# Final stage of a gated two-layer block: expert sums shared out among VectorE, ScalarE and GpSimd, the gate's bias and maximum moved, the normalisation fused

## The chip, the cores and the metric

The kernel runs on one core of one Trainium2 chip. The metric is the device time of one execution in microseconds. Shorter is better. The names used here are TensorE (PE; its weight loads are PEld), VectorE (DVE), ScalarE (ACT), GpSimd (POOL) and SyncE (SP, which here only issues DMAs).

## What is computed

The reference is a stack of cross-attention, a mixture of experts, a second cross-attention and a second mixture of experts. The change touches the last stage alone, which is the end of the second cross-attention and the whole second mixture, for 4 batches of 512 rows of 256 numbers:

```python
out = out @ w_out                       # (4, 512, 512) @ (512, 256)
att = layer_norm(out, out_gamma)
x = x + tanh(g_xattn[1]) * att
xn = layernorm(x)
probs = softmax(xn @ Wg + bg)           # 256 columns
idx = argmax(probs); p = probs[idx]; e_idx = idx % 8
h = relu(einsum('bsd,edf->besf', xn, We) + be)   # 8 experts, 256 x 256 each
x = x + tanh(g_ffn[1]) * (h of expert e_idx) * p
```

All eight experts are computed for every row, and a one-hot row `hot` chooses among them. As the largest probability is exp(0)/total, p is 1/total.

## The kernel before

The kernel is seven stages, one after the other, each with its own block and a barrier behind it. The last, `stage_final`, handles one batch per round, b = 0 to 3. A batch is QT = 4 tiles of 128 rows, s = 0 to 3. Each engine's program is written out by hand, and semaphores alone order the engines among each other. fp32 products are made of three products of a high and a low part (`product3`), so each split of an operand needs a copy on ScalarE (`..._hi`) and a subtraction on VectorE or GpSimd (`..._lo`).

TensorE's order in round b is: `experts(b, 0)` (24 matmuls of 512 columns into the four PSUM buffers `ex`, two experts in each), `project(b+1)` (48 matmuls of 256 columns into `tp`), four transposes of `hot` into `lg`, eight matmuls that fetch the chosen expert's bias (`be_rows`, L2513), `experts(b, 1)`, `experts(b, 2)`, `turn(b+1)` (eight transposes), `experts(b, 3)`, `gates(b+1)` (24 matmuls of 256 columns into `lg`). Each `experts` waits, buffer by buffer, until VectorE has read the previous tile's expert sums (`ex_read`).

VectorE's order in round b is: the logits with their bias (L2600), their maximum (L2603, L2604), after ScalarE's Exp the `max` and `max_index` of the probabilities (L2607, L2610), the one-hot row (L2614) and the weight (L2616, L2617). Then come the four tiles. For each of them it does eight multiply-adds out of PSUM, one per expert (L2629, L2626), then the bias row (L2633), the rectification and weight (L2634) and the sum with x (L2635). Between the tiles it does `residual(b+1)` (the layer norm of the projection, its gamma, the sum with x; L151, L161, L166, L2583), `normalise(b+1)` and `rows_low(b+1)`.

ScalarE makes the high parts, the Exp (L2552), the square roots (L175) and the copies of `hot_t` and `be_rows`. GpSimd adds the two halves of the attention's output, `ot` and `ot2` (L2417, 128x2048), and subtracts for `ot_lo` (L2420, 128x2048). SP issues the loads in a written order. The third and fourth pieces of the weights wait until a raw buffer is free (L2431).

Of the kernel before, what the change touches and what calls it, by code (L numbers as in the profile page):

```python
# [15 lines left out]
F32 = mybir.dt.float32  # L16
# [8 lines left out]
P = 128  # L25
B, S, D, CTX = 4, 512, 256, 1024
N = B * S
KC = D // P
# [2329 lines left out]
def stage_final(nc, x2s, o1s, wo, out_gamma, gates, gate2, wg, bg, we, be, out):  # L2358


    with Space(nc, "f") as sp:
# [3 lines left out]
        w_raw = [sp.sb(f"w_raw{i}", [P, EW]) for i in range(2)]  # L2365
        w_hi, w_lo = sp.sb("w_hi", [P, WN], F32R), sp.sb("w_lo", [P, WN], F32R)
        g_raw, tanh_g = sp.sb("g_raw", [P, 2]), sp.sb("tanh_g", [P, 2])
        gamma_row, bg_row, be_sb = sp.sb("gamma_row", [P, D]), sp.sb("bg_row", [P, D]), sp.sb("be_sb", [E, D])
# [5 lines left out]
        att, xn = sp.sb("att", [P, QT, D]), sp.sb("xn", [P, QT, D])  # L2374
        t_hi = [sp.sb(f"t_hi{i}", [P, KC, NT], F32R) for i in range(2)]
        t_lo = [sp.sb(f"t_lo{i}", [P, KC, NT], F32R) for i in range(2)]
        logits, probs = sp.sb("logits", [P, QT, D]), sp.sb("probs", [P, QT, D])
# [5 lines left out]
        acc, res = sp.sb("acc", [P, QT, D]), sp.sb("res", [P, QT, D])  # L2383
# [5 lines left out]
        w_loaded = [sp.sem(f"w_loaded{i}") for i in range(2)]  # L2389
        o_loaded = [sp.sem(f"o_loaded{i}") for i in range(2)]  # L2390
        w_hi_ready, w_ready, tanh_ready = sp.sem("w_hi_ready"), sp.sem("w_ready"), sp.sem("tanh_ready")
        o_whole = sp.sem("o_whole")
        o_hi_ready, o_ready, projected = (sp.sem(n) for n in ("o_hi_ready", "o_ready", "projected"))
        xn_ready, turned, t_hi_ready, t_ready = (sp.sem(n) for n in ("xn_ready", "turned", "t_hi_ready", "t_ready"))
        gated, max_ready, exped, hot_ready = (sp.sem(n) for n in ("gated", "max_ready", "exped", "hot_ready"))
        hot_turned, hot_moved, be_ready, be_moved = (sp.sem(n) for n in ("hot_turned", "hot_moved", "be_ready", "be_moved"))
        ex_full, ex_read, res_ready, stored, own = (sp.sem(n) for n in ("ex_full", "ex_read", "res_ready", "stored", "own"))

        WO, WG, WE = 0, OC * D, OC * D + KC * D
        pieces = [(WO, OC * D, wo.rearrange("(c p) n -> p c n", p=P), OC),  # L2400
                  (WG, KC * D, wg.rearrange("(c p) n -> p c n", p=P), KC)]
        for c in range(KC):
            pieces.append((WE + c * EW, EW, we[:, c * P:(c + 1) * P, :].rearrange("e p n -> p e n"), E))
# [3 lines left out]
        def _(pool):  # L2407
            pool.memset(eps[:], EPS).then_inc(made, 1)
            pool.memset(ident[:], 0.0).then_inc(made, 1)
# [4 lines left out]
                      allow_small_or_imprecise_dtypes=True).then_inc(made, 1)  # L2414
            for b in range(B):
# [8 lines left out]
        def _(sync):  # L2424
# [4 lines left out]
            for i, (at, n, src, c) in enumerate(pieces):  # L2429
                if i >= 2:  # L2430
                    sync.wait_ge(w_ready, i - 1)  # L2431
# [9 lines left out]
            for b in range(1, B):  # L2441
                if b >= 2:
                    sync.wait_ge(o_ready, b - 1)
# [252 lines left out]
```

## Time and profile before

| what | value |
|---|---|
| time before, median of 3 runs | 2509.79 us (2504.47 to 2513.53) |
| profiled execution | 2508.31 us, span 2506.6 us |
| final stage in the span | from 2268.7 to 2506.6 us, 237.9 us |
| busy over the whole span | PE 2169.0, DVE 1897.0, ACT 1507.6, POOL 332.2 us |
| TensorE clock granted, mean | 0.933 of full speed |

The profiled execution's own time stands 1.7 us above its span. This is what lies outside the first and last instruction. Positions such as 2319.06 are microseconds from the start of the span. The clock has two levels, 1.2 and 2.4 GHz, and is given as a share of the higher one. In a row of the timeline the first number is the start, the second the duration, and the bracket says how long the engine had been idle and what released it.

### The profile page before, as it was taken

How to read it: one execution, taken by the hardware profiler on the slowest of the kernel's cores; microseconds unless marked ns; L12 is line 12 of the kernel's file. 1: busy time of each engine (PE TensorE's matmuls, PEld its weight loads, DVE VectorE, ACT ScalarE, POOL GpSimd, SP SyncE). 2: the span in 40 equal slices, each digit the busy share in tenths (PEclk: the TensorE clock that was granted, in tenths of full speed). 3: DMA queues.
4: the chain of work that ended last, by engine and by line, in shares of the span. 5: the costliest groups of instructions: out<-in, count | busy, mean ns of one | idle time of the engine just before them, and what ended most of it. 6: DMA issues, size and time to landing. Idle time of an engine off the chain costs nothing. (4 is left out here: it accounts for less than half of the span.)

```text
span 2506.6 us, 46628 instructions
## 1 busy us (share of the span) xinstructions
PE 2169.0 (87%) x13540; PEld 1869.0 (75%) x13540; DVE 1897.0 (76%) x3480; ACT 1507.6 (60%) x2667; POOL 332.2 (13%) x401
## 2 busy tenths in 40 slices
PE   7599899899996857999999999968788889983787
PEld 6488687787785647999999999866667767772665
DVE  5799899899995566776777776724378888884887
ACT  3399799797993316666766666623267667762121
POOL 1230120200001001000100000022121111112200
PEclk9799999999998868999999999988889999996898
DMA  7621222212115735666666766645564444436100
GB/s 250 221 77 34 69 71 56 66 40 63 42 34 172 248 140 195 243 206 249 238 217 225 251 227 213 216 129 184 214 145 115 119 114 118 116 74 193 51 9 17
DMA packets 228495, 354.71 MB, mean 142 GB/s; under 512 B 79110, under 2 KB 137242, under 8 KB 228300
## 3 DMA queue, kind: packets, MB, share of 16 engines
q1 hardware_dynamic: 211388, 311.10, 38.7%
q0 software_dynamic: 9232, 28.83, 3.6%
q10 hardware_dynamic: 7680, 12.59, 2.1%
q8 instruction: 72, 1.18, 0.2%
q14 instruction: 123, 1.01, 0.1%
HBM read 271.47 MB, written 76.62 MB: 139 GB/s over the span
## 5 line engine op out<-in xcount | busy, mean ns | idle before, releaser
L954 DVE TENSOR_TENSOR a_pt_lo<-a_t,a_pt_hi 128x512 fp32r<-128x512 f32 x768 | 501.8, 685 | 77.3 <-ACT a_pt_hi L866 62.0
L866 ACT ACTIVATE a_pt_hi<-a_t 128x512 fp32r<-128x512 f32 x768 | 431.7, 597 | 185.4 <-PE a_t L788 150.1
L788 PE MATMUL a_t<-a_ident,a_p 128*128 128x128 f32 x3072 | 432.0, 279 | 29.0 <-DVE a_pt_lo L954 27.8
L859 ACT ACTIVATE a_p<-a_s,a_nmax 128x1024 f32<-128x1024 f32 x384 | 427.9, 1114 | 44.9 <-DVE a_nmax L946 35.1
L788 PEld LDWEIGHTS a_t<-a_ident,a_p 128*128 128x128 f32 x3072 | 359.1, 142 | 116.0 <-DVE a_pt_lo L954 44.7
L1895 DVE TENSOR_TENSOR e_w_lo<-e_raw,e_w_hi 128x1024 fp32r<-128x1024 f32 x276 | 323.3, 1221 | 52.6 <-ACT e_w_hi L1790 52.1
L801 PE MATMUL a_o<-a_pt_hi,a_vz 128*128 128x512 f32 x768 | 339.5, 442 | 7.7 <-issue 6.1
L946 DVE CUSTOM_DVE_ANT_0 a_s<-a_s,a_bias 128x1024 f32<-128x1024 f32 x256 | 313.0, 1223 | 4.2 <-PE a_s L777 2.6
L777 PE MATMUL a_s<-a_ks,a_qs 128*128 128x512 f32 x768 | 270.7, 408 | 44.4 <-DMA a_ks<-k0s 19.7
L802 PE MATMUL a_o<-a_pt_lo,a_vz 128*128 128x512 f32 x768 | 304.8, 397 | 0.0
L1790 ACT ACTIVATE e_w_hi<-e_raw 128x1024 fp32r<-128x1024 f32 x276 | 276.8, 1085 | 45.0 <-DMA e_raw<-in_L_ffn_W_dram 32.0
L1683 PE MATMUL e_l<-e_h_hi,e_w_hi 128*128 128x256 f32 x1024 | 286.6, 280 | 0.0
L1685 PE MATMUL e_l<-e_h_hi,e_w_lo 128*128 128x256 f32 x1024 | 285.2, 279 | 0.0
L1684 PE MATMUL e_l<-e_h_lo,e_w_hi 128*128 128x256 f32 x1024 | 284.9, 278 | 0.0
L777 PEld LDWEIGHTS a_s<-a_ks,a_qs 128*128 128x128 f32 x768 | 147.9, 194 | 82.7 <-POOL a_sel L643 20.1
L1685 PEld LDWEIGHTS e_l<-e_h_hi,e_w_lo 128*128 128x128 f32 x1024 | 192.5, 188 | 0.0
L1684 PEld LDWEIGHTS e_l<-e_h_lo,e_w_hi 128*128 128x128 f32 x1024 | 192.3, 188 | 0.0
L1683 PEld LDWEIGHTS e_l<-e_h_hi,e_w_hi 128*128 128x128 f32 x1024 | 192.2, 188 | 0.0
L946 DVE CUSTOM_DVE_ANT_0 a_s<-a_s,a_bias,a_sn 128x1024 f32<-128x1024 f32 x128 | 164.9, 1288 | 26.1 <-PE a_s L779 19.4
L801 PEld LDWEIGHTS a_o<-a_pt_hi,a_vz 128*128 128x128 f32 x768 | 146.9, 191 | 38.0 <-issue 18.6
L802 PEld LDWEIGHTS a_o<-a_pt_lo,a_vz 128*128 128x128 f32 x768 | 147.6, 192 | 15.1
L1826 ACT ACTIVATE e_g<-e_l,e_b_t 128x256 f32<-128x256 f32 x128 | 62.4, 488 | 159.5 <-PE e_l L1685 109.8
(378 smaller groups left out, 4120.2 us busy)
## 6 DMA issues: line engine op xcount, KB each, us to landing
e_raw<-in_L_ffn_W_dram SPq DMA_DIRECT2D x276, 512.0 KB, 5.6
a_ks<-k1s SPq DMA_DIRECT2D x64, 256.0 KB
a_ks<-k0s SPq DMA_DIRECT2D x192, 64.0 KB
k1s<-r_k_hi SPq DMA_DIRECT2D x8, 1024.0 KB, 4.3
k1s<-r_k_lo SPq DMA_DIRECT2D x8, 1024.0 KB, 7.0
v1s<-g_v_st SPq DMA_DIRECT2D x8, 1024.0 KB, 5.3
a_qs<-q1s SPq DMA_DIRECT2D x64, 128.0 KB
a_kl<-k1s SPq DMA_DIRECT2D x32, 256.0 KB
```

What stands on the lines that cost most here:

```text
L777: ins = pe.matmul(out, qs[i][:, t * P:(t + 1) * P], ks[i][:, at], start=True, stop=stacked)
L788: ins = pe.transpose(t_ps[t % 2][:, u * P:(u + 1) * P], p[j % NP][:, u, t * P:(t + 1) * P], ident[:])
L801: pe.matmul(o_ps[:], vz[i][:, t, e, :], pt_hi[t % NB4][:], start=first, stop=False)
L802: pe.matmul(o_ps[:], vz[i][:, t, e, :], pt_lo[t % NB4][:], start=False, stop=last).then_inc(weighed.sem, 1)
L859: act.activation(p[j % NP][:, t, :], s_ps[t % 2][:], ACT.Exp, bias=nmax[:, jb, t:t + 1], scale=-1.0, accum_out=sums[:, jb, t:t + 1]).then_ ...
L866: act.activation(pt_hi[t % NB4][:], t_ps[t % 2][:], ACT.Copy).then_inc(hi_moved.sem, 1)
L946: dve.tensor_tensor_reduce(s_ps[t % 2][:], s_ps[t % 2][:], bias[:, t if per_query else 0, :], 1.0, sn[:, jb, t:t + 1] if null else BIG, AL ...
L954: dve.tensor_tensor(pt_lo[t % NB4][:], t_ps[t % 2][:], pt_hi[t % NB4][:].bitcast(F32), ALU.subtract).then_inc(lo_moved.sem, 1)
L1683: pe.matmul(out, s_hi, m_hi, start=first, stop=False, skip_group_check=True)
L1684: pe.matmul(out, s_hi, m_lo, start=False, stop=False, skip_group_check=True)
L1685: return pe.matmul(out, s_lo, m_hi, start=False, stop=last, skip_group_check=True)
L1895: dve.tensor_tensor(w_lo[:, q, :], raw[q % RING][:], w_hi[:, q, :].bitcast(F32), ALU.subtract).then_inc(split.sem, 1)
```

## The change

- Expert sums: VectorE multiplies and adds experts 0 to 3 only (`accumulate`). ScalarE copies experts 4 to 7 out of PSUM, each scaled by its column of `hot`, into `part` (`parts`). GpSimd adds the four, and the bias row, in three instructions per tile (`total_of`: 128x512, 128x256, 128x256). VectorE adds the two sums (`merge`).
- ScalarE rectifies and weights each tile (`rectify`). One VectorE instruction per batch (`finish`, 128x1024) multiplies by the gate and adds x, after the next batch's first tile has been summed.
- Gate bias: two more matmuls per tile with a row of ones (K = 1) in `gates`. L2600 goes.
- The maximum and its index are taken by `max` and `max_index` straight from the logits in PSUM, ahead of the Exp and no longer behind it. L2603 goes.
- `residual`: (src - mean) * gamma in one instruction per tile out of PSUM, then times `scale` (1/deviation times the gate) plus x in one per tile. L166 goes, and L2583 becomes four.
- Start: every piece of the weights has a raw buffer of its own, so no load of weights waits. The attention's output is loaded first, and batch 0's `ot` is added, copied and subtracted in four slices, with the additions shared by VectorE and GpSimd.
- GpSimd's order in round b is: `low(b+1)`, `total_of(b,0)`, `add(b+2)`, `total_of(b,1)` to `total_of(b,3)`.

```diff
@@ gpsimd
+            def total_of(b, s):
+                n = QT * b + s
+                mine = part[s % 2]
+                pool.wait_ge(part_ready, EH * n + EH)
+                pool.tensor_tensor(mine[:, 0:2, :], mine[:, 0:2, :], mine[:, 2:4, :], ALU.add).then_inc(sum_made, 1)
+                pool.wait_ge(sum_made, 2 * n + 1)
+                pool.tensor_tensor(mine[:, 0, :], mine[:, 0, :], mine[:, 1, :], ALU.add).then_inc(sum_made, 1)
+                pool.wait_ge(sum_made, 2 * n + 2)
+                pool.wait_ge(be_moved, 2 * b + s // 2 + 1)
+                pool.tensor_tensor(mine[:, 0, :], mine[:, 0, :], be_rows[:, s, :], ALU.add).then_inc(summed, 1)
...
+            for c in range(OF, OC):
+                pool.tensor_tensor(ot[0][:, c, :], ot[0][:, c, :], ot2[0][:, c, :], ALU.add).then_inc(o_whole, 1)
...
+            add(1)
             for b in range(B):
+                if b + 1 < B:
+                    low(b + 1)
+                total_of(b, 0)
+                if b + 2 < B:
+                    add(b + 2)
+                for s in range(1, QT):
+                    total_of(b, s)
@@ sync
+            load_o(0)
+            load_w(0)
+            load_w(1)
...
+            load_w(2)
+            load_w(3)
+            sync.dma_start(xin[:, 0], x2s[0].rearrange("(s p) d -> p s d", p=P)).then_inc(x_loaded[0], 16)
@@ tensor
+                    pe.matmul(row, ones[:], bg_hi[:], start=False, stop=False)
+                    ins = pe.matmul(row, ones[:], bg_lo[:], start=False, stop=True)
                 ins.then_inc(gated, 1)
             def experts(b, s):
+                n = QT * b + s
                 for i in range(4):
+                    if n and i < 2:
+                        pe.wait_ge(ex_read, EH * (n - 1) + 2 * (i + 1))
+                    elif n:
+                        pe.wait_ge(part_ready, EH * (n - 1) + 2 * (i - 1))
@@ scalar
+            def parts(b, s):
+                n = QT * b + s
+                if n >= 2:
+                    act.wait_ge(merged, n - 1)
+                for e in range(EH):
+                    act.wait_ge(ex_full, 4 * n + 2 + e // 2 + 1)
+                    act.activation(part[s % 2][:, e, :], ex[2 + e // 2][:, e % 2, :], ACT.Copy,
+                                   scale=hot[:, s, EH + e:EH + e + 1]).then_inc(part_ready, 1)
+            def rectify(b, s):
+                act.wait_ge(merged, QT * b + s + 1)
+                act.wait_ge(weight_ready, b + 1)
+                if b:
+                    act.wait_ge(res_ready, b)
+                act.activation(rect[:, s, :], acc[:, s, :], ACT.Relu, scale=weight[:, s:s + 1]).then_inc(rect_ready, 1)
...
+                if b:
+                    rectify(b - 1, QT - 1)
+                act.wait_ge(hot_ready, b + 1)
+                parts(b, 0)
                 act.wait_ge(hot_turned, b + 1)
...
+                if more:
+                    norms[0].scalar(act, b + 1, eps[:])
+                parts(b, 1)
+                rectify(b, 0)
+                if more:
+                    norms[1].scalar(act, b + 1, eps[:])
+                parts(b, 2)
+                rectify(b, 1)
+                if more:
+                    turned_high(b + 1)
+                parts(b, 3)
+                rectify(b, 2)
+            rectify(B - 1, QT - 1)
@@ vector, residual(b)
+                for s in tiles:
+                    ins = dve.scalar_tensor_tensor(att[:, s, :], src[s], norm.mv[:, s, 0:1], gamma_row[:],
+                                                   ALU.subtract, ALU.mult)
+                dve.wait_ge(norm.roots_ready, b + 1)
+                steps.link(dve.reciprocal(norm.rstd[:], norm.dev[:]))
+                steps.link(dve.tensor_scalar(scale[:], norm.rstd[:], tanh_g[:, 0:1], None, ALU.mult))
                 dve.wait_ge(x_loaded[b], 16)
+                for s in tiles:
+                    ins = dve.scalar_tensor_tensor(xin[:, b, s, :], att[:, s, :], scale[:, s:s + 1], xin[:, b, s, :],
+                                                   ALU.mult, ALU.add)
@@ vector, the rounds
             for b in range(B):
+                more = b + 1 < B
+                choose(b)
                 if b:
+                    merge(b - 1, QT - 1)
+                accumulate(b, 0)
+                if b:
+                    finish(b - 1)
+                invert(b)
+                if more:
+                    residual(b + 1)
+                accumulate(b, 1)
+                merge(b, 0)
+                if more:
+                    normalise(b + 1)
+                accumulate(b, 2)
+                merge(b, 1)
+                if more:
+                    rows_low(b + 1)
+                accumulate(b, 3)
+                merge(b, 2)
+            merge(B - 1, QT - 1)
+            finish(B - 1)
```

`choose(b)` is four `max` out of `lg`, the negated maximum (`neg_max`, 128x4), four `max_index` out of `lg`, then the index's three small instructions and `hot`. The Exp waits for all of the `max_index` (`max_ready`), and the transposes of `hot` into `lg` wait for the Exp too (`exped`). `invert(b)` is the reciprocal of the total.

## Rows read from the trace of the kernel before

**Rows 1.** Start, four rounds: length, busy PE PEld DVE ACT POOL, clock, DMA, GB/s.
```profile
2268.70:2319.06 50.36, 14.16 (x81) 13.57 (x82) 22.06 (x39) 13.55 (x13) 13.34 (x7) 0.58 0.67 219
2319.06:2372.94 53.88, 40.15 (x190) 33.19 (x189) 48.27 (x98) 9.85 (x19) 14.65 (x4) 0.84 0.15 49
2372.94:2422.33 49.39, 40.62 (x194) 33.16 (x193) 41.15 (x99) 9.86 (x19) 4.59 (x1) 0.90 0.03 11
2422.33:2467.40 45.07, 39.28 (x196) 32.04 (x195) 38.02 (x100) 8.05 (x18) 0.00 (x0) 0.92 0.04 13
2467.40:2506.60 39.20, 26.86 (x97) 20.02 (x96) 27.04 (x66) 3.80 (x12) 0.00 (x0) 0.81 0.08 27
```

**Rows 2.** Timeline of the start: start us, us, what [idle before <-releaser].
```profile
2275.09 13.36 SPq L2432 DMA_DIRECT2D f_w_raw<-in_L_ffn_We_dram  x2
...
2293.54 1.92 ACT L2528 ACTIVATE f_w_hi<-f_w_raw 128x2048 fp32r<-128x2048 f32 x1 [5.54 <-DMA f_w_raw<-in_L_ffn_We_dram]
...
2297.70 1.42 DVE L151 BATCH_NORM_STATS2 f_norm_stats<-f_tp 128x6 f32<-128x256 f32 x4
...
2302.04 3.57 DVE L166 TENSOR_TENSOR f_att<-f_att,f_gamma_row 128x256 f32<-128x256 f32 x4
```

**Rows 3.** Chain that ended last, a round: start us, us, what.
```profile
2372.75 5.59 PE f_ex L105 x24
2378.34 5.70 PE f_tp L105 x48
2384.04 0.45 PE f_lg L2509 x4
...
2385.20 2.00 PE f_lg L2513 x8
...
2387.23 0.61 ACT f_be_rows L2560
...
2397.38 8.57 PE f_ex L105 x24
```

**Rows 4.** Timeline of TensorE at the last piece of the previous group.
```profile
2397.38 0.80 PE L105 MATMUL f_ex<-f_w_hi,f_t_hi 128*128 128x512 f32 x1 [4.39 <-DVE f_acc L2626]
```

**Rows 5.** Tile f_ex, VectorE's multiply-adds: ns min/median/max, first and last start.
```profile
L2626 DVE SCALAR_TENSOR_TENSOR f_acc<-f_ex,f_hot,f_acc x112: 483/484/486, 2330.4 to 2500.8; 128x256 f32<-128x256 f32 x112
```

**Rows 6.** Groups of VectorE's instructions by line in the final stage: busy us, mean ns.
```profile
L2607 DVE MAX8 f_top<-f_probs 128x8 f32<-128x256 f32 x16 | 6.9, 428 | 3.5 <-ACT f_probs L2552 2.7
L2583 DVE SCALAR_TENSOR_TENSOR f_xin<-f_att,f_tanh_g,f_xin 128x1024 f32<-128x1024 f32 x4 | 5.1, 1285 | 0.1
```

**Rows 7.** Timeline where VectorE and GpSimd work at the same time.
```profile
2353.15 4.02 DVE L2626 SCALAR_TENSOR_TENSOR f_acc<-f_ex,f_hot,f_acc 128x256 f32<-128x256 f32 x7
...
2356.18 4.58 POOL L2420 TENSOR_TENSOR f_ot_lo<-f_ot,f_ot_hi 128x2048 fp32r<-128x2048 f32 x1 [31.69 <-ACT f_ot_hi L2549]
...
2357.20 3.85 DVE L2633 TENSOR_TENSOR f_acc<-f_acc,f_be_rows 128x256 f32<-128x256 f32 x1
...
2360.72 4.68 POOL L2417 TENSOR_TENSOR f_ot<-f_ot,f_ot 128x2048 f32<-128x2048 f32 x1
2361.08 4.47 DVE L2634 TENSOR_SCALAR f_acc<-f_acc,f_weight 128x256 f32<-128x256 f32 x1
```

**Rows 8.** Groups of GpSimd and ScalarE over the whole span: busy us, mean ns.
```profile
L689 POOL TENSOR_TENSOR a_vz<-a_v_raw,a_vz 128x512 fp32r<-128x512 f32 x32 | 41.1, 1284 | 5.8 <-POOL a_vz L684 5.8
L689 POOL TENSOR_TENSOR a_vz<-a_v_raw,a_vz 128x128 fp32r<-128x128 f32 x64 | 27.5, 460 | 3.3 <-POOL a_vz L684 3.3
L2552 ACT ACT_TABLE_LOAD x4 | 5.1, 1283 | 0.1
L1810 ACT ACTIVATE e_x_hi<-e_tp 128x256 fp32r<-128x256 f32 x7 | 3.0, 430 | 0.0
```

**Rows 9.** Timeline of ScalarE, a square root for the next batch's norm.
```profile
2390.98 0.30 ACT L175 ACTIVATE f_norm_dev<-f_norm_mv,f_eps 128x4 f32<-128x4 f32 x1 [1.37 <-DVE f_norm_mv L154]
```

**Rows 10.** Timeline of the end of the stage.
```profile
2502.62 0.37 SPq L2448 DMA_DIRECT2D out_dram<-f_res  x1
```

More of the change, by code:

```diff
@@ new lines, in invert, with accumulate @@
+            def invert(b):
+                dve.wait_ge(exped, QT * b + QT)
+                if b:
+                    dve.wait_ge(rect_ready, QT * b)
+                dve.reciprocal(weight[:], total[:]).then_inc(weight_ready, 1)
+            def accumulate(b, s):
+                n = QT * b + s
+                if b:
+                    dve.wait_ge(rect_ready, n - QT + 1)
+                for e in range(EH):
+                    dve.wait_ge(ex_full, 4 * n + e // 2 + 1)
+                    if e:
+                        dve.wait_ge(ex_read, EH * n + e)
+                        ins = dve.scalar_tensor_tensor(acc[:, s, :], ex[e // 2][:, e % 2, :], hot[:, s, e:e + 1],
+                                                       acc[:, s, :], ALU.mult, ALU.add)
+                    else:
+                        ins = dve.tensor_scalar(acc[:, s, :], ex[0][:, 0, :], hot[:, s, 0:1], None, ALU.mult)
+                    ins.then_inc(ex_read, 1)
@@ new lines, in merge, with finish @@
+            def merge(b, s):
+                n = QT * b + s
+                dve.wait_ge(ex_read, EH * n + EH)
+                dve.wait_ge(summed, n + 1)
+                dve.tensor_tensor(acc[:, s, :], acc[:, s, :], part[s % 2][:, 0, :], ALU.add).then_inc(merged, 1)
+            def finish(b):
+                dve.wait_ge(rect_ready, QT * b + QT)
+                if b:
+                    dve.wait_ge(stored, 16 * b)
+                dve.scalar_tensor_tensor(res[:], rect[:], tanh_g[:, 1:2], xin[:, b], ALU.mult, ALU.add
+                                         ).then_inc(res_ready, 1)
@@ L2594, in _ @@
+            for i in range(1, len(pieces)):
+                weights_low(i)
+            dve.wait_ge(tanh_ready, 1)
             residual(0)
@@ L2596, in _ @@
             rows_low(0)
+            dve.wait_ge(made, 5)
             for b in range(B):
[L2598 to L2604 removed]
@@ L2642 @@
+                merge(b, 1)
+                if more:
+                    rows_low(b + 1)
[3 more added lines that the diff above has]
+            finish(B - 1)
 INPUTS = ["x", "ctx_1024", "mask_Bx1xSxS2_ik1", "mask_BxS2_bf1", "g_xattn", "g_ffn",
```

247 lines of the change are left out of this document (131 added, 116 removed).

## The prediction

> **What bounds the stage now.** I read the chain of waits first, then the busy time by stretch, then the timelines of the final stage. Only that stage is touched, so 2268.7 us of the span stay as they are and 237.9 us are in play. Split at the ends of `gates`, it has a start of 50.4 us, rounds of 53.9, 49.4 and 45.1, and a last stretch of 39.2 [rows 1]. The reader is to see that VectorE is busy for 38 to 48 us of each of the first three rounds and TensorE for 39 to 41. VectorE is the bound, and TensorE stands close behind it. Part of TensorE's time is lost to its own waits: the mean granted clock is 0.84 to 0.92 there [rows 1]. After it had waited 4.4 us for VectorE [rows 4], the next 24 expert matmuls took 8.57 us, against 5.59 for 24 that followed other work [rows 3]. So a wait of that size costs 3.0 us more behind it.
>
> **VectorE's new round.** It keeps 16 of 32 expert operations. Seven take 4.02 us [rows 7], 0.57 apart, with a little between groups 0.59: 9.4 us. Choosing is four maxima at 0.43 [rows 6], four index searches taken at the same price, and five small instructions of about 0.2 (an estimate; the trace has 0.30 for as small a one on ScalarE [rows 9]): 4.5 us. Out of PSUM a maximum may cost more. The multiply-add that reads PSUM takes 0.48 [rows 5], and 0.05 on eight operations is 0.4 us, which lies under `project` (below). Four merges at 0.46 are 1.8, `finish` is 1.3 [rows 6], the residual 5.8 (the 1.85 of its statistics, four products out of PSUM at 0.48, two small ones, four times a quarter of the 1.285 [rows 6] with a fixed part), the normalisation 3.9, the low parts 1.3, the reciprocal 0.2. That sums to 28 us, against some 45 before. VectorE's work no longer is the bound by itself.
>
> **TensorE's floor.** Four times 5.59 for the experts, 5.70 for the projection, 0.45 and 2.00 for the transposes and the bias rows [rows 3], 1.1 for `turn`, and 24 gate matmuls at 5.70/48 = 0.12, 2.85. The eight new bias matmuls are priced from the same row, 0.95, and up to twice that at the lower clock. Sum 35.5 us. Three rounds can't be shorter than 106 us. They were 148.3.
>
> **GpSimd.** 128x512 costs 1.28 us and 128x128 0.46 [rows 8], so 128x256 about 0.73. A `total_of` is 1.28 + 2 x 0.73 and handshakes, 2.8 us. Four of them with `low` 4.6 and `add` 4.6 [rows 7] make 20.4 us per round, up from 4.6 to 14.7 [rows 1]. It is idle half the time, but see what it does to VectorE. A VectorE instruction with both ends in SBUF stood still until GpSimd's 128x2048 was done, 3.85 and 4.47 us for two that take 0.43 and 0.35 elsewhere [rows 7]. One that takes an operand from PSUM never did: 112 lie between 483 and 486 ns [rows 5]. The two engines then take turns, one instruction each. In the new round `neg_max`, the index's small ones, `merge`, `scale`, the normalisation's products and perhaps the four residual sums and `finish` are of the first kind.
>
> The Trainium skill (SBUF — State Buffer, "Who interferes with whom") says that a VectorE instruction with two SBUF inputs waits for a GpSimd one that reads SBUF, and is held for all of it. The stalled L2633 agrees. No row here shows a `scalar_tensor_tensor` of two SBUF inputs beside GpSimd. By the rule it waits too, by its opcode (like L2626's) it would not.
>
> **A round, from G = the end of `gates(b)`.** TensorE does `experts(b,0)` until G+5.6 and `project(b+1)` until G+11.3. Meanwhile `low(b+1)` holds `neg_max` until about G+4.7, `hot` is ready at G+7.5, the Exp ends at G+8.9 (its table is loaded ahead, after the copy of `ot_hi`, as now), and `parts(b,0)` (four at 0.43 [rows 8], 0.40 apart) ends at G+11.0. All of this lies under the projection's 11.3, so this stall and the bias addition, the reduce and the Exp's wait that go count for nothing. If the cover were gone, the stall would cost 2.7. The transposes, the copy and the bias rows end at G+14.5, and `experts(b,1)` follows until G+20.1.
>
> ScalarE's first copy of `be_rows` ends at T = G+15.1 (0.61 [rows 3]). From here it decides. ScalarE's order puts the square root behind both copies, a table load of 1.28 [rows 8] and 0.30 [rows 9], so `scale` is wanted at T+2.4. GpSimd meanwhile adds the bias rows and begins `add(b+2)` at T+0.7, until T+5.3. `scale` stands still for 2.9 us. Then the four residual sums run into `total_of(b,1)` and take turns with its three instructions, 2.7 us more, 0 if such an instruction doesn't wait. The residual ends at T+9.7 = G+24.8 and not at G+19.2. Behind it on VectorE stands `accumulate(b,1)`, whose first two reads free a PSUM buffer for `experts(b,2)`: at G+26.0. TensorE has waited 5.9 us and pays the 3.0 of [rows 3, 4], so it ends at G+34.6. `turn` 1.1, `experts(b,3)` 5.6 and `gates` 3.8 give **G+45.2**. Where there is no `add(b+2)`, in round 2, `scale` and the sums are done before `total_of(b,1)` begins. TensorE waits under 1 us, and the round is 37, taken as 38. So the three rounds are 45.2 + 45.2 + 38 = 128.4 instead of 148.3, a gain of 19.9. Bounds: without any of these stalls 3 x 36.6 = 110, and if VectorE's 28 and GpSimd's 20.4 lay end to end, 48.4 each or 145.
>
> **The start.** The last piece of We was held 13.4 us in SP's queue and ended ScalarE's wait at 2293.54. The norm's statistics could begin at 2297.70 [rows 2]. Now nothing holds it. About 4.7 MB had come by 2286, near 300 GB/s, and with 5.1 MB ahead of its end it should land at about 2288. ScalarE's 1.92 and VectorE's 2.3 put the statistics at 2292.4, 5.3 earlier (3 to 7). The slices of `ot` and the projection are through by 2290 and don't decide. `add(1)` now falls on the residual or the norm: it stalled L166 by some 2.2 [rows 2], and here costs up to 4.6, taken as 4, while the fused residual saves 3.4 before the stall. The statistics-to-`turn` stretch is 0.5 longer, the bias matmuls at the lower clock 1.4. First choice at 2319.06 - 5.3 + 0.5 + 1.4 = 2315.7 (bounds 2311 and 2319).
>
> **The end.** The last stretch had 35.2 us from its choice to the store at 2502.62 [rows 10] and 4.0 after it. Now `experts(3,1)` begins at G+12 as before, takes 7.5 at the low clock, then 11.2: G+30.7. Behind it stand `parts` 0.9, `total_of` 2.8, `merge` 0.5, `rectify` 0.4 and `finish` 1.3: 36.7 us. So the hand-over through three engines costs 1.5 (0 to 3).
>
> **Sum.** 2315.7 + 128.4 + 36.7 + 4.0 = 2484.8 us of span, plus the 1.7 around it: 2486.5, say **2487**, against 2508.3 for the profiled run and a median 1.5 above that.
>
> **ScalarE** goes to some 21 us per round and hides under TensorE, if Relu needs no table of its own. Copy ran under both tables in use. No row shows a Relu. The Trainium skill (ScalarE: Activation LUTs, "Table sets: the hidden batching unit") says relu and copy are in every set. If it were otherwise, about four loads at 1.28 [rows 8] per round, one ahead of each second norm, would add near 5 per round, and the time would be about 2502.
>
> **Rivals, with chances.**
> - *Forecast*, 0.50: VectorE behind GpSimd in rounds 0 and 1, TensorE otherwise. 2476 to 2494.
> - *No stalls that matter*, 0.22: `add` and `total_of` fall beside PSUM work, or the residual sums don't wait. 2311 + 110 + 36 + 5.7 = 2463, and with one stall left 2470. For it: all stalls of before sat on a few instructions. Against it: `add(b+2)` is released by the very copy that stands before the square root.
> - *Turns everywhere*, 0.20: merges, norm products and `finish` wait too, TensorE stays at the lower clock more. 2318 + 138 + 38 + 5.7 = 2500; the Relu case has the same time and is in here.
> - *Slower*, 0.04, one mechanism, on the shared path of VectorE and GpSimd: VectorE and GpSimd strictly one after the other, 48.4 plus the 3.0 of a cold TensorE and the 2.2 of the square root's wait, 53.6 a round, 2316 + 161 + 37 + 5.7 = 2520. It decides above 52 us a round. The 112 undisturbed multiply-adds [rows 5] speak against it.
> - *No change*, 0.04: the same at 50 us a round, 2509.
>
> The range is 2466 to 2501; it leaves out the full gain and the last two. A measurement here tells 0.3%, 7.5 us, from no change. Faster 0.91, same 0.05, slower 0.04.
>
> **What would show it.** In the profile after, the three rounds near 45, 45, 38. `scale` with a duration near 3 us in rounds 0 and 1 and 0.2 in round 2. TensorE idle 4 to 6 us before `experts(b,2)`, released by VectorE. L2626's durations still 484. The first `max` at about 2316. Wrong, if the longest idle of TensorE ends on `part` or on `hot_t`, if VectorE's PSUM reads stretch, or if every `merge` shows a stall.

## The result and the profile after

| | before | after |
|---|---|---|
| time, median | 2504.47 us (2501.52 to 2513.53, 5 runs) | 2484.58 us (2479.26 to 2492.55, 5 runs) |
| ratio after to before, 95% interval | | 0.9907 (0.9889 to 0.9926) |
| profiled execution | 2508.31 us, span 2506.6 | 2484.58 us, span 2482.8 |
| stage's first load issued | 2268.7 | 2263.2 |
| stage's length | 237.9 us | 219.6 us |
| TensorE clock granted, mean | 0.933 | 0.936 |

The change is faster by 0.93%, and the forecast was 2487. The same kernel was run again later, beside other runs of before (median 2510.03): median 2487.43 (2473.49 to 2492.06, 6 runs), ratio 0.9912 (0.989 to 0.9934). Its profiled execution had a stage of 212.4 us, 7.2 shorter than in the table. It was the fastest of its six (2473.49 us, the others 2482.67 to 2492.06). Both are needed below.

Of the 23.8 us between the two profiled spans, 5.6 lie ahead of the stage, in code that is the same in both. Over the 14 profiled executions of this study this start of the stage lay between 2259.4 and 2277.0. It is therefore no effect of the change, and stage lengths are the fairer measure. They fell by 18.3 us, and in the repeat by 25.5. 21.8 had been forecast.

**By stretch.** These are the five stretches of the kernel after, split where each batch's first `max` begins, to be read against [rows 1]: length, busy PE PEld DVE ACT POOL, clock, DMA, GB/s.

```profile
2263.14:2312.97 49.83, 19.42 (x89) 16.67 (x90) 26.53 (x44) 13.93 (x16) 14.84 (x11) 0.57 0.68 232
2312.97:2360.56 47.59, 42.20 (x197) 34.20 (x197) 26.92 (x69) 17.62 (x38) 17.16 (x14) 0.87 0.12 43
2360.56:2405.26 44.70, 39.33 (x197) 32.10 (x197) 30.07 (x71) 17.80 (x39) 20.77 (x15) 0.92 0.04 12
2405.26:2444.46 39.20, 38.47 (x197) 31.68 (x197) 27.15 (x71) 16.12 (x38) 14.75 (x13) 0.96 0.04 15
2444.46:2482.80 38.34, 26.72 (x108) 20.68 (x108) 15.98 (x40) 12.09 (x33) 11.38 (x12) 0.86 0.08 28
```

VectorE went from 38 to 48 us per round to 27 to 30 (forecast 28). GpSimd stands at 15 to 21 (forecast 20.4 where it has both `low` and `add`). In round 2 TensorE works 38.5 of 39.2 us, so it alone is the bound there. In rounds 0 and 1 there are 5.4 us in which it does nothing.

**Where those 5.4 us are.** The timeline of round 0, to be read against [rows 4, 7]: start us, us, what, and in brackets the idle time before it with its releaser.

```profile
2331.63 4.61 POOL L2420 TENSOR_TENSOR f_ot<-f_ot,f_ot 128x2048 f32<-128x2048 f32 x1
2332.91 0.18 DVE L2686 RECIPROCAL f_norm_rstd<-f_norm_dev 128x4 f32<-128x4 f32 x1 [2.35 <-ACT f_norm_dev L175]
2333.13 3.14 DVE L2687 TENSOR_SCALAR f_scale<-f_norm_rstd,f_tanh_g 128x4 f32<-128x4 f32 x1
2336.30 3.14 DVE L2690 SCALAR_TENSOR_TENSOR f_xin<-f_att,f_scale,f_xin 128x256 f32<-128x256 f32 x4
2336.90 1.40 POOL L2431 TENSOR_TENSOR f_part<-f_part 128x512 f32<-128x512 f32 x1 [0.66 <-ACT f_part L2601]
...
2340.61 0.79 PE L105 MATMUL f_ex<-f_w_hi,f_t_hi 128*128 128x512 f32 x1 [4.66 <-DVE f_acc L2739]
...
2422.84 0.23 DVE L2687 TENSOR_SCALAR f_scale<-f_norm_rstd,f_tanh_g 128x4 f32<-128x4 f32 x1
```

This is the forecast chain, link by link. `add(2)` starts before `scale` (L2687), which stands for 3.14 us until the addition is over. In round 2, where there is no `add`, it takes 0.23. Not everything without a PSUM operand is held: the reciprocal just ahead (L2686) reads and writes SBUF, lies wholly inside the addition, and takes its usual 0.18 us. The four residual sums (L2690) then meet `total_of(0,1)` and take 3.14 us instead of 1.67. `accumulate(0,1)` comes late, and TensorE has waited 4.66 us. The chain that ended last shows the price behind the wait, as [rows 3] did for before. Here it is for round 1 (start us, us, what):

```profile
2377.60 0.31 ACT f_norm_dev L175
...
2378.14 3.13 DVE f_scale L2687
...
2381.70 2.75 DVE f_xin L2690 x3
...
2385.61 7.99 PE f_ex L105 x24
2393.59 0.87 PE f_tp L2519 x8
2394.47 5.61 PE f_ex L105 x24
```

24 expert matmuls took 7.99 us behind a wait of 4.65 and 5.61 where there was none. VectorE's multiply-adds out of PSUM stand beside all of GpSimd's work and are untouched by it, as in [rows 5]. The tile's row gives ns min/median/max:

```profile
L2739 DVE SCALAR_TENSOR_TENSOR f_acc<-f_ex,f_hot,f_acc x48: 482/483/486, 2317.5 to 2470.4; 128x256 f32<-128x256 f32 x48
```

**The start and the gates.** The same chain at the start:

```profile
2290.92 3.60 DVE f_scale L2687
...
2303.59 1.65 PE f_lg L105 x6
2305.24 0.51 PE f_lg L2537
2305.74 0.21 PE f_lg L2538
...
2312.86 8.44 PE f_ex L105 x24
```

`gates(0)` takes from 2303.59 to 2312.86, 9.27 us, against 4.80 for the 24 matmuls of before. The two one-row bias matmuls of each tile (L2537, L2538) take 0.72 per tile, 2.9 in all. The granted clock is 0.50 from 2303.6 to 2318.5, so the 24 others run at the lower level to the end, and so do the first 13 of the 24 expert matmuls behind them. The 24 take 8.44 us. In the later rounds, at full clock, a tile's `gates` is 0.90 + 0.31 + 0.12:

```profile
2401.21 0.90 PE f_lg L105 x6
2402.12 0.31 PE f_lg L2537
2402.43 0.12 PE f_lg L2538
```

Six such matmuls alone are worth 0.71 (an eighth of [rows 3]'s 5.70). The one-row pair thus costs 0.62 in each tile but the first, where it costs 0.43, and 2.3 us per round (5.16 against 2.85).

### The profile page after: what moved, and what is told of

It is laid out like the page before. It is cut to its first block and busy times, and to the rows that moved or that the text cites. A ratio compares the mean times of both kernels' runs of the same rounds, so it can differ in the third digit from the quotient of the medians.

```text
span 2482.8 us, 46732 instructions
## 1 busy us (share of the span) xinstructions
PE 2175.6 (88%) x13572; PEld 1873.0 (75%) x13572; DVE 1845.4 (74%) x3377; ACT 1541.4 (62%) x2750; POOL 377.5 (15%) x453
## 5 line engine op out<-in xcount | busy, mean ns | idle before, releaser
L1790 ACT ACTIVATE e_w_hi<-e_raw 128x1024 fp32r<-128x1024 f32 x276 | 277.3, 1086 | 44.1 <-DMA e_raw<-in_L_ffn_W_dram 32.1
L801 PEld LDWEIGHTS a_o<-a_pt_hi,a_vz 128*128 128x128 f32 x768 | 146.9, 191 | 37.9 <-issue 18.6
L684 POOL CAST a_vz<-a_v_raw 128x128 fp32r<-128x128 f32 (+1 forms) x96 | 35.8, 401 | 858.8 <-DMA a_v_raw<-v0s 502.6
```

The source lines that it names most:

```text
L801: pe.matmul(o_ps[:], vz[i][:, t, e, :], pt_hi[t % NB4][:], start=first, stop=False)
```

## The experiments

Each group shared a chip and its runs of before. These had medians of 2509.62, 2509.91 and 2510.03. Lengths are those of one profiled execution, split as above.

| kernel | median us | ratio to before (95%) | stage = start + rounds + end |
|---|---|---|---|
| the change, again | 2487.43 | 0.9912 (0.989 to 0.9934) | 212.4 = 50.6 + 42.7, 41.4, 39.2 + 38.4 |
| root early | 2481.32 | 0.9887 (0.987 to 0.9903) | 214.2 = 50.4 + 45.5, 40.6, 39.2 + 38.4 |
| add late | 2492.91 | 0.9932 (0.9916 to 0.9949) | 223.4 = 51.2 + 48.0, 45.2, 39.0 + 39.9 |
| add early | 2480.01 | 0.9888 (0.9864 to 0.9912) | 209.6 = 49.8 + 41.7, 39.2, 39.0 + 39.9 |
| no gate bias | 2473.68 | 0.9861 (0.9844 to 0.9877) | 201.5 = 45.1 + 38.7, 40.6, 37.0 + 40.0 |
| bias first | 2482.67 | 0.9886 (0.9869 to 0.9902) | 213.8 = 46.5 + 43.8, 44.1, 39.6 + 40.0 |
| We waits | 2478.39 | 0.9886 (0.9868 to 0.9903) | 214.0 = 51.9 + 43.1, 41.4, 39.2 + 38.4 |
| no split | 2487.25 | 0.991 (0.9891 to 0.993) | 215.7 = 49.9 + 43.8, 44.6, 42.1 + 35.2 |
| three edits | 2467.46 | 0.9848 (0.9821 to 0.9874) | 193.8 = 46.0 + 36.4, 38.0, 36.5 + 36.9 |
| three edits, again | 2472.08 | 0.9849 (0.9826 to 0.9872) | 194.2 = 45.1 + 36.4, 37.9, 36.5 + 38.4 |
| three edits, no split | 2473.14 | 0.9851 (0.9828 to 0.9874) | 204.4 = 45.9 + 38.1, 44.5, 41.0 + 35.0 |
| three edits, last batch unsplit | 2461.02 | 0.9807 (0.9785 to 0.9829) | 193.1 = 46.9 + 36.5, 38.0, 38.0 + 33.5 |

One of the four executions of "add early" took 5428.9 us, no trace of it was taken, and the ratio leaves it out.

Two cautions for this table. First, whether the residual sums and `total_of(b,1)` collide differs between executions, as shown below under "The same kernel twice". In the profiled executions they collided in rounds 0 and 1 of the change's first profile and of "bias first", and not in those of "the change, again", "no gate bias" and "We waits". So stage lengths from one profile each don't price an edit by themselves. Second, the ratios of "root early", "add early", "bias first" and "We waits" are alike (0.9886 to 0.9888), each some 5 to 6 us better than the change's 0.9907 and 0.9912. "We waits" leaves GpSimd's order and the bias as they are. So the medians don't tell what each of these four edits is worth alone. What each did is read from its rows.

### Who pays for GpSimd's addition

*Root early.* The square root is taken before the bias rows, so that `scale` comes before `add(b+2)`.

```diff
                 ins.then_inc(hot_moved, 1)
+                if more:
+                    norms[0].scalar(act, b + 1, eps[:])
                 act.wait_ge(be_ready, b + 1)
...
-                if more:
-                    norms[0].scalar(act, b + 1, eps[:])
                 parts(b, 1)
```

> The changed kernel, with ScalarE's square root for the residual put ahead of its wait for the bias rows and so ahead of the two copies of be_rows. Theory (the late root lets add(b+2) in front of scale, and VectorE is then held behind GpSimd): scale is ready before GpSimd begins add(b+2) and takes 0.2 us instead of 3.1 in rounds 0 and 1, the four residual sums take 1.7 instead of 3.1, TensorE's wait of 4.7 us before experts(b,2) goes, and with it its low clock: rounds of 47.6 and 44.7 us become about 40 and 38, the third stays near 38 to 39. Whole kernel 12 to 16 us faster than the changed one. Rival (TensorE's own order and the bias matmuls set the round, the wait for VectorE only fills a gap): rounds 0 and 1 come down by less than 3 us each.

`scale` takes its 0.23, but the stall hasn't gone. It fell on the next instruction of the same kind. VectorE's timeline in round 0 of this kernel:

```profile
2337.41 0.23 DVE L2687 TENSOR_SCALAR f_scale<-f_norm_rstd,f_tanh_g 128x4 f32<-128x4 f32 x1
2337.67 7.54 DVE L2690 SCALAR_TENSOR_TENSOR f_xin<-f_att,f_scale,f_xin 128x256 f32<-128x256 f32 x4
```

The four sums took 7.54 us instead of 1.67, and 6.51 in round 1. TensorE waited 3.70 and 1.14 us, less than in the change, because the sums had begun earlier and were over 1.0 and 2.0 us sooner. In round 1 `experts(1,1)` also ran in part at the lower clock, so TensorE came to the wait later. By the ratios the kernel gained some 5 us on the change, not the 12 to 16 expected.

*Add late.* `add(b+2)` comes after `total_of(b,1)`.

```diff
                 total_of(b, 0)
+                total_of(b, 1)
                 if b + 2 < B:
                     add(b + 2)
-                for s in range(1, QT):
+                for s in range(2, QT):
                     total_of(b, s)
```

> The changed kernel, with GpSimd's add(b+2) put behind total_of(b,1). The root stays late. Theory of the shared path: scale is free (0.2 us) and the four residual sums, now at the time at which the scaled sums of tile 1 are not yet there, are free too (1.7 us): the residual of rounds 0 and 1 ends as in round 2, and these rounds come down by 5 to 6 us each, to round 2's 39.2 and, in round 0 with the low clock at its start, 42. Whole kernel 10 to 12 us faster. The normalisation's products may then meet add(b+2) and lose up to 4 us of that again; in that case 2 to 4 us per round. Rival (ScalarE's late root alone is what VectorE waits for): no more than 1 us per round.

`scale` and sums are undisturbed (0.23 and 1.67), and the norm's products pay:

```profile
2342.01 1.68 DVE L2691 SCALAR_TENSOR_TENSOR f_xin<-f_att,f_scale,f_xin 128x256 f32<-128x256 f32 x4
...
2349.41 6.63 DVE L161 TENSOR_SCALAR f_xn<-f_xin,f_norm_mv,f_norm_rstd 128x256 f32<-128x256 f32 x4
```

They take 6.63 and, in round 1, 7.28 us against 1.38, and `turn(b+1)` is late. The norm's statistics (L151, 1.39 us beside `total_of`) and its reciprocal (0.18 inside the addition), which have no PSUM operand either, are not held. 10 to 12 us less had been expected. It was the slowest kernel of the study after before itself.

*Add early.* `add(b+2)` comes right behind `low(b+1)`, while TensorE still has some 11 us of `experts(b,0)` and `project(b+1)`.

```diff
                     low(b + 1)
-                total_of(b, 0)
                 if b + 2 < B:
                     add(b + 2)
-                for s in range(1, QT):
+                for s in range(QT):
                     total_of(b, s)
```

> The changed kernel with GpSimd's add(b+2) moved in front of total_of(b,0), behind low(b+1), where TensorE is busy with experts(b,0) and project(b+1) for 11 us. Two runs before showed that a root taken earlier and an add placed later each only give the 4.6 us hold to another VectorE instruction. Theory (the hold costs what stands behind it, and here only the choice does, which has 3 us to spare): scale 0.2 us and the residual sums 1.7 to 2 us in rounds 0 and 1, no wait of TensorE before experts(b,2) above 1 us, rounds 0 and 1 down from 47.6 and 44.7 to about 42 and 39.5. 10 us faster than the changed kernel. Rival (the choice is late too and hot holds up the bias rows): transposes of hot wait, and the rounds come down by under 3 us.

Here `scale` takes 0.23 and the sums 1.67 in every round, TensorE waits at most 0.3 us for VectorE to free `ex`, and rounds 0 and 1 come to 41.7 and 39.2 us. Against the change's first profile that is 5.9 and 5.5 us less, against its second, in which nothing collided, 1.0 and 2.2. The addition costs something only through what stands behind the instruction that it stops. Of its three places, only the one under cover left VectorE's chain to TensorE undisturbed. By the ratios the kernel gained some 5 us, as "root early" did, and 10 had been expected.

### The same kernel twice

> The changed kernel itself, unaltered, so that the three others of this group have it on the same chip. Ratio to the kernel before near the 0.991 of its first measurement, final stage near 219.7 us, rounds near 47.6, 44.7 and 39.2, unless the moment at which the scaled sums of tile 1 are ready shifts against the residual: where GpSimd's total_of(b,1) comes 2 us later, as in the run with the held load, rounds 0 and 1 are 43 and 42.

The repeat is a result in itself. Its round 0 took 42.7 us instead of 47.6. The timeline of round 0 in it:

```profile
2329.11 3.09 DVE L2687 TENSOR_SCALAR f_scale<-f_norm_rstd,f_tanh_g 128x4 f32<-128x4 f32 x1
...
2332.24 1.67 DVE L2690 SCALAR_TENSOR_TENSOR f_xin<-f_att,f_scale,f_xin 128x256 f32<-128x256 f32 x4
...
2334.42 1.27 POOL L2431 TENSOR_TENSOR f_part<-f_part 128x512 f32<-128x512 f32 x1 [2.25 <-ACT f_part L2601]
...
2335.07 0.50 PE L105 MATMUL f_ex<-f_w_hi,f_t_hi 128*128 128x512 f32 x1 [1.60 <-DVE f_acc L2739]
```

`scale` is held as before, but the sums were over by 2333.9, before `total_of(0,1)` began at 2334.42, so no turns were taken. In this execution TensorE ran part of `experts(0,1)` at the lower clock (matmuls of 0.63 us between 2327.2 and 2330.2). That made `parts(0,1)`, and `total_of` behind it, about 1.6 us later. TensorE's wait shrank to 1.60, and the 24 matmuls behind it took 5.87. Rounds 0 and 1 were 4.9 and 3.3 us shorter. Of the 4.9, 1.1 came from `experts(0,0)`, which left the lower clock sooner and took 7.32 instead of 8.44. So a clock dip *ahead* of the collision went with 3 to 4 us less per round. The order held wherever `scale` was held in a profile: a dip in `experts(b,1)` and no turns in "again", "We waits" and "no gate bias", no dip and turns in the first profile and in "bias first". No run sets the dip by itself, so that it decides is argued from this order and the times. Which of the two happens differs from one execution of one program to another.

*We waits.* The last piece of We is again held until the first pieces have been split.

```diff
             load_w(2)
+            sync.wait_ge(w_ready, 2)
             load_w(3)
```

> The changed kernel, with the load of the last piece of We held back in SP's queue until the gate's weights are split (w_ready 2), and with it everything that SP issues later. Theory (the start gained 5 us because this load no longer waits): the last piece lands 5 to 8 us later, the first norm statistics move from 24.0 us after the stage's first instruction to 29 to 32, and the kernel is 5 to 8 us slower than the changed one. Rival (the start is set by ot, its slices and the projection): less than 2 us.

That kernel was expected to lose 5 to 8 us. The start lost 2.1 (the statistics began 26.1 into the stage, not 24.0). Both of its collisions fell out the harmless way, as in the repeat (sums 1.67, TensorE's waits 1.62 and 1.60), and the median shows no loss. The expectation missed twice: the late load held the start by less than half of what was priced, and everything behind the start had been taken as fixed.

### The gate's bias

*No gate bias.* Both bias matmuls are left out, so the logits have no bias, and the output is not the reference's.

```diff
-                             stop=False)
-                    pe.matmul(row, ones[:], bg_hi[:], start=False, stop=False)
-                    ins = pe.matmul(row, ones[:], bg_lo[:], start=False, stop=True)
+                    ins = product3(pe, row, [...])
```

> The changed kernel without the eight bias matmuls of each gates (the gate's bias is left out of the computation). In the profile of the changed kernel a gates takes 5.2 us at the full clock where 24 matmuls by the row of 48 are 2.85, and 9.3 at the start, where the clock stayed at the low level from 2303.6 to 2318.5 us. Theory A (the two matmuls of one row between the others cost a pause each, and hold the granted clock low): three gates at 2.9 us, the first at 4.8 with the clock rising inside it, and the first experts at 5.6 and not 8.4: 7 us less at the start, 2.3 less in each of the three rounds, 13 to 14 in all. Theory B (they cost their own duration, and the low clock at the start has another cause): 2.9 less at the start and 1 to 2 per round, the clock still low until 2318: 6 to 8 in all.

The chain of this kernel at the start:

```profile
2306.17 4.56 PE f_lg L105 x24
2310.73 5.60 PE f_ex L105 x24
```

4.56 and 5.60 replace 9.27 and 8.44, which is 7.5 us for eight matmuls of one row. Round 2, which has no collision, falls from 39.2 to 37.0. Rounds 0 and 1 (38.7 and 40.6) can't be read as the bias alone, since their collisions fell out the harmless way too (sums 1.67, waits 1.62 and 1.78). By the ratios the kernel is 12 to 13 us faster than the change, near the 13 to 14 of theory A.

*Bias first.* The bias opens each PSUM buffer with two matmuls of 512 columns, ahead of the products. At the start that is before `turn(0)`.

```diff
+            def bias(b):
...
+                for i in range(2):
+                    for k, row in enumerate((bg_hi, bg_lo)):
+                        pe.matmul(lg[i][:], ones[:], row[:].unsqueeze(1).broadcast_to([1, 2, D]), start=k == 0, stop=False)
...
             project(0)
             pe.wait_ge(made, 5)
+            bias(0)
             turn(0)
             gates(0)
...
                 experts(b, 3)
                 if more:
+                    bias(b + 1)
                     gates(b + 1)
```

> The changed kernel with the bias put into lg first, by two matmuls of 512 columns for each PSUM buffer (four in all, not eight of 256), for batch 0 ahead of turn(0), where TensorE waits anyway, for the others ahead of gates(b+1). Theory A (the one-row matmuls among the others cost pauses and hold the clock low): the first gates as without any bias, 4.8 us with the clock rising inside it, first experts 5.6 us; in each later round four matmuls at 0.25 and one or two pauses of 0.2, 1.3 instead of 2.3: about 7 + 3 = 10 us less in all. Theory B: 3 less at the start and 1 per round, 6 in all, the clock still low in the first experts.

```profile
2318.14 5.19 PE f_lg L105 x24
2323.33 5.60 PE f_ex L105 x24
```

`gates(0)` is down to 5.19, the experts behind it to 5.60, and the start to 46.5. The later rounds have 1.10 + 3.07 us instead of 5.16. So nearly all of the cost at the start, and 1.0 of the 2.3 us in the later rounds, went when the one-row matmuls no longer stood between others. The bias still costs 1.3 per round. The run changed the place and the number together (four of 512 columns for eight of 256), so it doesn't part the two. Its rounds 0 and 1 still hold the collision. Round 2 stayed at 39.6, since the granted clock was 0.50 for 6.1 us there (2425.9 to 2432.0), where the change had 3.4 us of it (2421.0 to 2424.4). The profiled execution was the slowest of its five (2492.52 us).

### All three together, and the split by itself

*Three edits* is "add early", "root early" and "bias first" in one.

> Three edits together: add(b+2) in front of total_of(b,0), the residual's square root ahead of the bias rows, and the bias first into lg by 512-column matmuls. If they add up: start 46.5 us, rounds of about 38 each, end 39 to 40: a final stage of 200 us against 219.7 for the changed kernel, and the whole kernel about 18 us faster than the changed one, ratio to the kernel before near 0.983.

> The three edits (add early, root early, bias first), a second time, beside the changed kernel on one chip. 0.984 to 0.986 of the kernel before, 13 to 19 us faster than the changed kernel, final stage 194 us.

The three rounds of it, in the same columns as above:

```profile
2316.01:2352.44 36.43, 35.70 (x193) 29.72 (x192) 28.29 (x70) 17.21 (x38) 16.57 (x15) 1.00 0.20 73
2352.44:2390.45 38.01, 37.28 (x193) 30.75 (x192) 31.39 (x71) 17.89 (x40) 21.14 (x15) 0.96 0.04 14
2390.45:2426.93 36.48, 35.75 (x193) 29.75 (x192) 28.97 (x71) 16.45 (x39) 15.82 (x13) 1.00 0.05 16
```

In rounds 0 and 2 TensorE works 35.7 of 36.4 us at a clock of 1.00. That is its floor (forecast 35.5). VectorE still stands still for GpSimd. One hold, as in rounds 0 and 2, costs nothing under the 11 us of cover. In round 1 both `low(2)` and `add(3)` land on the choice, 2.80 us in `neg_max` and 2.93 in the index, and the chain that ended last runs through them:

```profile
2353.90 2.79 DVE f_neg_max L2716
...
2358.33 2.95 DVE f_e_i L2721
```

That round took 38.0 us, 1.6 more. In the second profile it took 37.9, with the clock at 1.00 throughout and TensorE idle for 1.5 us instead of 0.7. So the cover has an end, and two holds pass it.

*No split* leaves the rest of the change and gives all eight experts back to VectorE. `parts` and `total_of` go, and `merge` adds the bias row.

```diff
-                for e in range(EH):
+                for e in range(E):
                     dve.wait_ge(ex_full, 4 * n + e // 2 + 1)
...
-                dve.tensor_tensor(acc[:, s, :], acc[:, s, :], part[s % 2][:, 0, :], ALU.add).then_inc(merged, 1)
+                dve.tensor_tensor(acc[:, s, :], acc[:, s, :], be_rows[:, s, :], ALU.add).then_inc(merged, 1)
```

> The changed kernel with the expert sums back on VectorE alone: eight multiply-adds per tile and the bias row added by VectorE, no parts on ScalarE, no total_of on GpSimd. All other parts of the change stay. VectorE's round goes from 28 to about 37.5 us. Theory X (the split is what takes VectorE off the path): rounds 0 to 2 at 44 us or more, the kernel 10 us or more slower than the changed one. Theory Y (with the bias, the maximum and the fused residual gone from VectorE, 37.5 us fit under TensorE's chain, and without total_of GpSimd runs add(b+2) right behind low(b+1), where nothing waits for it, so that scale takes 0.2 us): rounds 40 to 42, and the kernel within 4 us of the changed one, either way.

> The three edits together with the expert sums back on VectorE alone (its add(b+2) already stands behind low(b+1)). It asks what the split is worth once the stalls and the bias matmuls are out of the way. In the run with VectorE alone the chain went through VectorE from scale to the last multiply-add of the batch, 42 to 44.6 us a round, of which 2.3 were the wait for the root. Theory (the split pays only where TensorE, not a stall, sets the round): VectorE's own 37.5 us and its waits give rounds of 40 to 41 against 36.4 to 38, an end of 35 against 37: a final stage of 201 to 204 us against 194, 7 to 9 us slower than the three edits with the split. Rival (VectorE alone suffices): within 3 us of it.

Without the three edits, the kernel with no split stands at 0.991 and the change itself at 0.9907 and 0.9912. With them both stand at 0.985. So the split, which gives the change its name, bought nothing that these medians show. In the profiled executions it gains in round 2 (39.2 against 42.1) and loses at the end (38.3 against 35.2). In rounds 0 and 1 of the first profile the collisions eat what it gains (47.6 and 44.7 against 43.8 and 44.6). In the repeat, without them, it gains 1.1 and 3.2. With the three edits the profiled stages say otherwise, 194 us against 204.4. In round 1 of the unsplit kernel VectorE stands in two small instructions of the choice, and the projection waits for `low`:

```profile
2355.22 3.83 DVE L2712 TENSOR_SCALAR f_e_i<-f_top_i 128x4 uint32<-128x4 uint32 x1
...
2359.08 0.39 PE L105 MATMUL f_tp<-f_w_hi,f_ot_hi 128*128 128x256 f32 x1 [2.39 <-POOL f_ot_lo L2424]
2359.09 4.53 DVE L2713 CAST f_e_f<-f_e_i 128x4 f32<-128x4 uint32 x1
```

Yet the medians of these two kernels are 1.1 us apart. The profiled execution of "three edits, again" was the fastest of its six (2458.60 us, the others 2469 to 2475). Where the other five lost 11 to 17 us no trace shows, and this stays open.

*Last batch unsplit.* On top of the three edits the split is kept for batches 0 to 2 only. In the last batch nothing but TensorE follows, and VectorE does all eight experts.

```diff
+                last = b == B - 1
+                for e in range(E if last else EH):
```

> The three edits, and the last batch summed by VectorE alone, since it has nothing of a next batch to do and the hand-over ScalarE, GpSimd, VectorE stands at the very end. From the last expert matmul to the store the changed kernel takes about 6.2 us (last two scaled sums, total_of 2.8, merge, rectify, finish), the run with VectorE alone 3.6 or so. End 34.5 to 35.5 us against 36.9; 1.5 to 2.5 us faster than the three edits.

The end of that kernel on VectorE, ScalarE and SP:

```profile
2450.59 1.07 DVE L2752 SCALAR_TENSOR_TENSOR f_acc<-f_ex,f_hot,f_acc 128x256 f32<-128x256 f32 x2 [0.33 <-PE f_ex L105]
2451.58 0.75 DVE L2763 TENSOR_TENSOR f_acc<-f_acc,f_be_rows 128x256 f32<-128x256 f32 x2
2452.03 0.91 ACT L2617 ACTIVATE f_rect<-f_acc,f_weight 128x256 f32<-128x256 f32 x2 [5.09 <-DVE f_acc L2763]
2452.97 1.28 DVE L2773 SCALAR_TENSOR_TENSOR f_res<-f_rect,f_tanh_g,f_xin 128x1024 f32<-128x1024 f32 x1 [0.64 <-ACT f_rect L2617]
```

The last expert matmul ended at 2450.55, and 3.7 us later `finish` is done (2454.25). In the kernel after it ended at 2472.58, and `part`, `total_of`, `merge`, `rectify` and `finish` take 6.2 us (to 2478.78). Its chain:

```profile
2454.03 18.55 PE f_ex L105 x72
...
2472.98 0.48 ACT f_part L2601
...
2473.52 1.26 POOL f_part L2431
...
2474.86 0.72 POOL f_part L2433
...
2475.63 0.77 POOLq L73
...
2476.49 0.44 DVE f_acc L2749
...
2476.95 0.52 ACT f_rect L2609
...
2477.50 1.28 DVE f_res L2755
```

This is the fastest kernel of the study: 2461.02 us, ratio 0.9807, 26 us under the change on the same chip (2487.43). Its five executions lie within 3.6 us of each other, where those of the three edits alone spread over 16.5. The end of 33.5 against 36.9 and 38.4 explains 3 to 5 of the 11 us between the two medians. The rest belongs to the same open point.

## Why the prediction was right

The sign, the size and the mechanism were right. But some of its terms were off and made up for one another, and part of the agreement is luck. The stage took 3.5 us more than forecast, and it began 5.6 us earlier than was taken for it, which has nothing to do with the change. The terms of the stage, against the two profiled executions of the kernel after (2269 + 216 was the forecast span):

| term | forecast | first | again |
|---|---|---|---|
| start to first choice | 47.0 | 49.8 | 50.6 |
| round 0 | 45.2 | 47.6 | 42.7 |
| round 1 | 45.2 | 44.7 | 41.4 |
| round 2 | 38 | 39.2 | 39.2 |
| end | 40.7 | 38.3 | 38.4 |
| sum | 216.1 | 219.6 | 212.4 |

- **`add(b+2)` holds `scale`: right.** 2.9 us had been forecast. It was 3.14, 3.12 and 3.09. All three moves of root and addition bear out that the hold belongs to GpSimd's instruction and falls on what VectorE comes to next. Which instructions can be held was put too widely, as all with both ends in SBUF. Held were `tensor_scalar` and the cast within SBUF (`scale`, `neg_max`, the index, the norm's products) and those with two SBUF inputs (the residual sums). The reciprocal and the statistics were not. The forecast took the stall as 2.9 us of delay, and its price depends on the cover.
- **The residual sums take turns with `total_of(b,1)`: right in kind, but not in every execution.** 2.7 us had been forecast and it was 1.5 (3.14 against 1.67) in both rounds of the first execution, and nothing in the repeat. GpSimd's 128x512 addition was longer too, 1.40 us instead of 1.28. The 7.54 us of "root early" settles the question that the trace of before couldn't answer. A `scalar_tensor_tensor` with two SBUF inputs does wait. This is what the Trainium skill's rule says (SBUF — State Buffer, "Who interferes with whom"), and what the rival by opcode denied.
- **TensorE waits and then pays the low clock: right.** A wait of 5.9 with 3.0 behind it had been forecast. It was 4.66 and 4.65, with 2.7 and 2.4 behind it. Behind waits of 1.6 the price was 0.3. The full term stands only where the turns are taken.
- **The bias matmuls: the failed step.** Priced at 0.95 per round and 1.4 at the start, they cost 2.3 per round (5.16 against 2.85) and 4.5 at the start (9.27 against 4.80), and 2.8 more in `experts(0,0)`, which stayed at the lower clock for its first 5.7 us (1.7 more in the repeat). The step took a one-row matmul of 256 columns for one like those around it. "No gate bias" and "bias first" both brought the start down, to 45.1 and 46.5, which shows the cause. The pair also costs more than its own time: 0.43 by itself, and the six products behind it went from 0.71 to 0.90. Why one-row matmuls do this no run shows.
- **The start otherwise: right in size.** 5.3 us had been forecast from the earlier We, and it was 5.0 (statistics 24.0 us into the stage, not 29.0). That We alone gave it isn't shown. Holding its last piece again cost only 2.1, though this hold ended earlier than the one in before, and the order of the loads and the slices of `ot` had changed as well. `add(1)` held `scale` for 3.60, forecast up to 4.6. The bias accounts for the missing 2.8 us (3.1 more at the start than it was given).
- **The choice: right.** `neg_max` stood for 1.8 us in rounds 1 and 2, and no cost came of it. A maximum out of PSUM might have cost more. It didn't, 420 ns on average against the 428 of [rows 6].
- **Round 0.** Forecast 45.2, it came out at 47.6: 2.8 of cold experts and 1.4 of gates more, less 1.2 of wait, and 0.3 less of low clock behind it. In the repeat the turns weren't taken, and it was 42.7. That both rounds came near 45.2 in the first profile is in part luck: of the five that were profiled with `scale` held, two took turns.
- **Round 2.** 39.2 against 38: the bias again, 1.35.
- **The end: too dear.** 36.7 us to the store had been forecast. It was 34.4, because `experts(3,1)` began 9.6 us after the choice and not 12. The bias rows took 1.99 at full clock, where the trace of before had them at 3.77. "As before" was wrong here twice: in the trace of before `experts(3,1)` began 13.2 us after the choice (2480.6 against 2467.4), and the choice ahead of it was now shorter. The hand-over through three engines costs 2.5 to 3 us (6.2 against 3.7 behind the last matmul, 38.3 against 35.2 for the whole end), twice the 1.5 forecast.
- **ScalarE: right.** Relu and Copy brought no table load. There are four for the square root and four for the Exp, as before, and so the Trainium skill's word (ScalarE: Activation LUTs, "Table sets: the hidden batching unit") agrees with the trace here.

Of the rivals, *no stalls that matter* (2463) is near what the kernel becomes with the addition under cover, the root early and the bias first: 2467 and 2472, and 2461 with the last batch unsplit. *Turns everywhere*, *slower* and *no change* are refuted for this kernel. The longest `merge` took 1.06 us, and VectorE's PSUM reads kept their 483 ns. The difference between 2487 and the medians (2484.58 and 2487.43) is less than the 7 us by which two profiled stages of one program differ, so agreement to 2 or 3 us is luck.

## What to carry to other kernels

A long GpSimd instruction can stop VectorE until it ends, at the next instruction of the kinds that wait, and neither engine's busy time tells its price. Look for what stands behind the instruction that it will stop, and put the long one where TensorE has work in hand, but not two of them under one cover. One-row matmuls strewn between full ones cost more here than their own time, so try them gathered and first. Where a chance collision moves a stage by 7 us, take more than one profile before an edit is given the credit. A split among engines that shortens a round lengthens the last one by its hand-overs, so end on one engine.

## What was unexpected

- Eight one-row matmuls strewn through `gates(0)`, with no wait in them, went with a clock that stayed at its lower level for 14.9 us (the gates and the first 13 of the 24 experts; they took 9.27 + 8.44 us). Without them the same stretch took 4.56 + 5.60.
- A stretch of low clock in front of a collision can save more than it costs. Where one made `total_of` 1.6 us later, GpSimd missed the residual sums, and the rounds were 3 to 4 us shorter.
- One program's stage varied by 7.2 us between two executions, nearly all of it through that. So one profile doesn't show whether a collision is there for good.
